# Adjacency labels as bf16, memsets as carriers of waits, and other slot tables in a four-model graph kernel

## The diff under test

ScalarE converts the labels of a tail to bf16 in a tile of its own (`adjB`, one for each of the two sets of tail buffers), and VectorE compares that tile. The next load of labels waits for the conversion instead of the compares. The one-column copies of VectorE become one-column memsets. All slot numbers differ; the diff is cut to those of the feed-forward part, the main attention, the counts and the exponentials.

```diff
-FF1_AT = (80, 89, 222, 231)
-GELU_AT = (71, 96, 312, 342)
-GH_AT = (88, 176, 376, 417)
-GL_AT = (174, 337, 380, 403)
-FF2_AT = (303, 328, 536, 557)
-FF2_LOW_AT = (385, 535, 577, 580)
+FF1_AT = (20, 21, 142, 189)
+GELU_AT = (94, 114, 390, 439)
+GH_AT = (209, 213, 428, 453)
+GL_AT = (102, 322, 334, 438)
+FF2_AT = (242, 302, 477, 503)
+FF2_LOW_AT = (419, 452, 515, 526)
...
-M_SCORES, M_T, M_MAX, M_EXP = 394, 424, 406, 571
-M_ET, M_ET_COPY, M_RECIP = 625, 654, 646
-M_AGG, M_HP, M_N1_RS, M_HN = 676, 704, 870, 838
-M_HT, M_HT_COPY, M_HTH, M_HTL = 995, 1044, 1067, 1119
+M_SCORES, M_T, M_MAX, M_EXP = 329, 459, 437, 524
+M_ET, M_ET_COPY, M_RECIP = 546, 668, 624
+M_AGG, M_HP, M_N1_RS, M_HN = 629, 726, 743, 911
+M_HT, M_HT_COPY, M_HTH, M_HTL = 961, 1092, 1120, 1087
-COUNT_AT = (64, 159, 416, 436)
-TREE_AT = (391, 439)
+COUNT_AT = (107, 131, 447, 456)
+TREE_AT = (426, 467)
+G3_LABELS = 7
...
-G2_EXP = (1492, 1726, 1961, 2060)
+G2_EXP = (1537, 1800, 1989, 2057)
...
+                self.adjB = sb("adjB" + tag, [P, G, P], BF16)[:, :, :]
...
-                    sp.wait_ge(*work[0].oh_ready(Seg(it, 2, r - 1), 2))
+                    sp.wait_ge(*work[0].adjB_ready(Seg(it, 2, r - 1), 1))
...
+                if h == G3_LABELS:
+                    act.wait_ge(*w.adjT_loaded(q, 1))
+                    if not w.first(it, s):
+                        act.wait_ge(*w.oh_ready(Seg(it, 2, s - 1), 2))
+                    act.activation(w.adjB[:, :, :], w.adjT[:, :, :], ACT.Copy).then_inc(w.adjB_ready.sem, 1)
...
-                dve.tensor_copy(idleV[:, 1 + i:2 + i], idleV[:, 0:1])
+                dve.memset(idleV[:, 1 + i:2 + i], 0.0)
...
-                        dve.wait_ge(*w.adjT_loaded(q, 1))
+                        dve.wait_ge(*w.adjB_ready(q, 1))
...
-                        i = dve.tensor_scalar(w.oh[:, v, :, :], w.adjT[:, :, :], k * (NLAB // 2) + v, None,
+                        i = dve.tensor_scalar(w.oh[:, v, :, :], w.adjB[:, :, :], k * (NLAB // 2) + v, None,
                                               ALU.is_equal)
```

More of the change, by code:

```diff
@@ L30 @@
 MASKED = -1e30
-FF1_AT = (80, 89, 222, 231)
-GELU_AT = (71, 96, 312, 342)
-GH_AT = (88, 176, 376, 417)
-GL_AT = (174, 337, 380, 403)
-FF2_AT = (303, 328, 536, 557)
-FF2_LOW_AT = (385, 535, 577, 580)
-M_N2, M_N2_RS, M_XN, M_XB, M_X1 = 160, 125, 202, 257, 196
-M_LN0, M_LN0_RS, M_Z0, M_MASK, M_DIAG = 4, 98, 55, 168, 179
-M_SCORES, M_T, M_MAX, M_EXP = 394, 424, 406, 571
-M_ET, M_ET_COPY, M_RECIP = 625, 654, 646
-M_AGG, M_HP, M_N1_RS, M_HN = 676, 704, 870, 838
-M_HT, M_HT_COPY, M_HTH, M_HTL = 995, 1044, 1067, 1119
@@ L73 @@
-G2_SUM = (1268, 1464, 1719, 1908)
-G2_LEAKY = (1327, 1507, 1821, 1931)
-G2_MAX = (1387, 1511, 1843, 1997)
-G2_EXP = (1492, 1726, 1961, 2060)
[L77 to L84, removed]
+FF1_AT = (20, 21, 142, 189)
+GELU_AT = (94, 114, 390, 439)
+GH_AT = (209, 213, 428, 453)
@@ new lines @@
+GL_AT = (102, 322, 334, 438)
+FF2_AT = (242, 302, 477, 503)
+FF2_LOW_AT = (419, 452, 515, 526)
+M_N2, M_N2_RS, M_XN, M_XB, M_X1 = 173, 86, 250, 281, 207
+M_LN0, M_LN0_RS, M_Z0, M_MASK, M_DIAG = 0, 55, 125, 247, 140
+M_SCORES, M_T, M_MAX, M_EXP = 329, 459, 437, 524
[4 more added lines that the diff above has]
+TREE_AT = (426, 467)
+N_AT = (340, 836, 2238)
+N_RS = (335, 874, 2184)
@@ new lines @@
+N_Z = (416, 840, 2279)
+N_ZT = (443, 947, 2260)
+N_ZT_COPY = (442, 1012, 2387)
+G3_LABELS = 7
+G1_MASK = 251
+G1_V = (471, 476, 478, 482)
+G1_V_COPY = (495, 518, 530, 562)
+G1_SCORES, G1_T, G1_MAX, G1_EXP = 510, 646, 549, 648
+G1_ET, G1_ET_COPY, G1_RECIP, G1_AGG, G1_ELU_EXP, G1_ELU = 627, 688, 680, 639, 696, 829
+G2_V = (1001, 1017, 1018, 1028)
+G2_V_COPY = (1034, 1056, 1095, 1106)
+G2_BT, G2_BT_COPY = 1037, 1125
+G2_SUM = (1322, 1533, 1757, 1957)
+G2_LEAKY = (1353, 1556, 1849, 1988)
+G2_MAX = (1391, 1567, 1869, 1995)
@@ L86 @@
+G2_EXP = (1537, 1800, 1989, 2057)
+G2_ET = (1517, 1748, 1963, 2109)
+G2_ET_COPY = (1599, 1825, 2049, 2075)
+G2_AGG = (1691, 1885, 2064, 2127)
+G2_AGG_COPY = (1803, 1991, 2058, 2105)
+G2_BACK, G2_X3 = 2141, 2208
+G3_CNT, G3_CNT_COPY, G3_RES = 2236, 2318, 2372
+G3_OUT = (2312, 2321, 2373, 2374)
+G3_SUM = (2376, 2384)
 PIECES_AT = ((-3, 60), (-3, 270), (-1, 330), (0, 40), (0, 260), (1, 60), (1, 260), (2, 60), (3, 60), (4, 60), (5, 60), (6, 60))
@@ L386, in build @@
             w.neg1_ready = tail_signal(w, "neg1_ready")
+            w.adjB_ready = tail_signal(w, "adjB_ready")
             w.q_bn = tail_signal(w, "q_bn", 3)
@@ L1027, in main @@
                         dve.wait_ge(*i_aw0(0, i_aw0.per))
-                    dve.tensor_copy(idleV[:, 6:7], idleV[:, 0:1])
+                    dve.memset(idleV[:, 6:7], 0.0)
                     for g in range(GM):
@@ L1040, in main @@
                     dve.wait_ge(*t_ready(c.n, 1))
-                    dve.tensor_copy(idleV[:, 7:8], idleV[:, 0:1])
+                    dve.memset(idleV[:, 7:8], 0.0)
                     for g in range(GM):
@@ L1105, in tail @@
                     dve.wait_ge(*w.t1_ready(q, 1))
-                    dve.tensor_copy(idleV[:, 8:9], idleV[:, 0:1])
+                    dve.memset(idleV[:, 8:9], 0.0)
                     for g in range(G):
```

## The computation

```python
# x: (64, 128, 256) f32; adj: (64, 128, 128) int32 of 0 and 1
h = relu(layernorm(x)); x = x + gat_transformer(h, adj)  # 3 layers: attention, norm, 256->1024->256 GELU, norm
h = relu(layernorm(x)); x = x + elu(softmax(mask(leaky(e_i + e_j))) @ (h @ W))
h = relu(layernorm(x)); x = x + relu(eight_head_attention(h, adj))
h = relu(layernorm(x))
out = h + einsum('bni,doi->bno', h, weights)             # last model
out = out + take(bias, adj, axis=0).sum(axis=2)          # bias: (16, 256), one row per label
x = x + out
```

## The kernel as it stood

| | |
|---|---|
| median of 3 runs | 2111.98 us (2111.18 to 2114.19) |
| profiled execution | 2110.2 us, span 2108.5 us |
| TensorE matmuls | 1898.5 us busy (90%) |
| VectorE | 1661.1 us (79%) |
| ScalarE | 1575.2 us (75%) |
| GpSimd | 910.2 us (43%) |
| 900 to 1100 us of the span | TensorE 183.13, VectorE 166.39, ScalarE 155.79 us busy |
| 2000 to 2050 us | TensorE 29.36, VectorE 40.28, ScalarE 30.21 us busy |

### Profiler output for the unedited kernel

One profiled execution on the slowest core, in us unless ns is written; L12 is line 12 of the kernel. 1 busy time (PEld: TensorE's weight loads), 2 busy tenths in 40 slices (PEclk: granted clock), 3 DMA queues, 4 the chain that ended last, 5 costly groups with the idle time before them and its releaser, 6 DMA issues.

```text
span 2108.5 us, 44544 instructions
## 1 busy us (share of the span) xinstructions
PE 1898.5 (90%) x14821; PEld 1767.1 (84%) x14821; DVE 1661.1 (79%) x5361; ACT 1575.2 (75%) x4082; POOL 910.2 (43%) x863
## 2 busy tenths in 40 slices
PE   4999899989999999998999989998999999999754
PEld 4999789988898898987989888998889888898643
DVE  7766878787788977788877887878777898777775
ACT  3777597877879678786878869787787968788463
POOL 2545544454434454354434544444444455444300
PEclk9999999999999999999999999999999999999966
DMA  3301010110001111010101101011010111001011
GB/s 111 102 21 31 6 47 22 57 38 25 27 21 59 36 35 36 26 45 28 46 21 44 51 7 45 21 59 36 25 46 11 56 31 47 21 31 41 15 47 40
DMA packets 69494, 79.96 MB, mean 38 GB/s; under 512 B 4380, under 2 KB 59780, under 8 KB 69252
## 3 DMA queue, kind: packets, MB, share of 16 engines
q1 hardware_dynamic: 68864, 76.62, 11.5%
q10 hardware_dynamic: 388, 0.29, 0.1%
HBM read 68.24 MB, written 8.65 MB: 36 GB/s over the span
## 4 chain that ended last, share of the span: by engine, by line
issue 34%; POOL 20%; DVE 17%; PE 14%; ACT 13%; POOLq 0%; DVEq 0%; ACTq 0%
POOL gl L761 12%; POOL rstd L722 5%; PE ps L1464 4%; ACT u L903 4%; PE ps L1317 2%; DVE st L974 2%; PE ps L1483 2%; ACT gf L938 2%; DVE u L1080 2%; DVE z L986 2%; DVE u L1090 2%; ACT z L909 1%; POOL xt L733 1%; ACT L938 1%; PE ps L1498 1%
## 5 line engine op out<-in xcount | busy, mean ns | idle before, releaser
L761 POOL TENSOR_TENSOR gl<-gf,gh 128x512 fp32r<-128x512 f32 x384 | 518.2, 1362 | 194.9 <-ACT gh L950 194.9
L722 POOL TENSOR_TENSOR rstd<-mv,mhalf 128x2 f32<-128x2 f32 (+1 forms) x269 | 208.3, 781 | 696.7 <-DVE mv L980 696.7
L1464 PE MATMUL ps<-hTh,W1h 128*128 128x256 f32 x1536 | 339.1, 303 | 11.1 <-ACT gf L938 11.1
L938 ACT ACTIVATE gf<-ps,cols 128x256 f32<-128x256 f32 x768 | 314.9, 477 | 44.0 <-PE ps L1464 37.9
L1464 PE MATMUL ps<-hTl,W1h 128*128 128x256 f32 x1536 | 313.9, 287 | 0.0
L1464 PE MATMUL ps<-hTh,W1l 128*128 128x256 f32 x1536 | 313.8, 286 | 0.0
L1483 PE MATMUL ps<-W2h,gh 128*128 128x258 f32 x1536 | 273.6, 300 | 3.7 <-DVE wx L1001 2.0
L1464 PEld LDWEIGHTS ps<-hTh,W1h 128*128 128x128 f32 x1536 | 240.6, 194 | 13.7 <-issue 9.8
L1483 PE MATMUL ps<-W2l,gh 128*128 128x258 f32 x1536 | 247.0, 283 | 0.0
L950 ACT ACTIVATE gh<-gf 128x512 fp32r<-128x512 f32 x384 | 234.3, 634 | 10.5 <-issue 7.9
L1464 PEld LDWEIGHTS ps<-hTh,W1l 128*128 128x128 f32 x1536 | 242.1, 193 | 0.0
(11 more groups left out here) (237 smaller groups left out, 4116.2 us busy)
## 6 DMA issues: line engine op xcount, KB each, us to landing
u<-target_rows SPq DMA_DIRECT2D x60, 512.0 KB, 4.1
xc<-in_x_dram SPq DMA_DIRECT2D x64, 128.0 KB, 4.0
xt<-in_x_dram SPq DMA_DIRECT2D x16, 512.0 KB, 4.8
out_dram<-V SPq DMA_DIRECT2D x15, 512.0 KB, 3.2
u<-in_L_gnn_W_dram SPq DMA_DIRECT2D x12, 512.0 KB, 3.8
adjM<-in_adj_dram SPq DMA_DIRECT2D x32, 128.0 KB, 2.1
adjT<-in_adj_dram SPq DMA_DIRECT2D x15, 256.0 KB, 4.2
xc<-target_rows SPq DMA_DIRECT2D x4, 512.0 KB, 3.9
```

Source lines behind the costliest of these rows:

```text
L722: pool.tensor_tensor(rstd[i][:, :], mv[i][:, :, 1], mhalf[:, 0:ng[i]], ALU.pow).then_inc(out_ready.sem, 1)
L761: pool.tensor_tensor(gl[:, (FP * o + p) % NS, :], gf[:, (FP * o + p) % NG, :], gh[:, (FP * o + p) % NS, :].bitcast(F32), ALU.subtract).the ...
L938: i = act.activation(gf[:, (FP * o + p) % NG, c * CM:(c + 1) * CM], ps[:, FF1 + p % 2, c * CM:(c + 1) * CM], ACT.Gelu, bias=b1T[:, l, 2 * ...
L1464: ins = pe.matmul(ps[:, FF1 + p % 2, c % 2 * CM:(c % 2 + 1) * CM], w[:, l, k, c * P:(c + 1) * P], v[s % 2][:, k, :], start=(i == 0 and k = ...
```

## A guess before measuring

TensorE, busy 1898.5 of 2108.5 us, was taken to set the time, losing short waits; a third of 58.9 us, some 20 us, less about 4 us for ScalarE gave 16 us: 2096 us, between 2064 and 2121 us.

## Timing with the edit

The edit saved 1.8% of the run time.

The changed kernel takes 2072.74 us (2071.48 to 2078.25, 4 runs) against 2112.77 us (2111.18 to 2114.19, 4 runs) beside it: a ratio of 0.9821, 95% interval 0.9803 to 0.9839, some 38 us faster (40 us by the two medians). The prediction was 2096 us.

The account below looks back on a forecast made before the run.

Parts of the forecast that it names:

- VectorE's saving: On VectorE, busy 1661.1 us: about 50 us less work from cheaper compares, plus a few microseconds from memset carriers.
- 50 us from the compares: VectorE's 240 integer label compares, 427 ns each, were to fall to an estimated 220 ns with bf16 operand and result.
- a few from the carriers: VectorE's one-column copies that carry waits, 154 ns each: memsets have no read and may give back a few microseconds.
- the share that comes through: In TensorE's waits on VectorE: only a third of 58.9 us, some 20 us, was to come through as time saved.
- three of TensorE's waits that name VectorE: TensorE's waits for aggregated rows (24.6 us), normalised tail rows (18.8 us) and normalised main rows (15.5 us), 58.9 us together.
- 4 us for ScalarE: Cost of 16 label conversions on ScalarE, 715 ns each, 11.4 us, early in a tail's first slot; about 4 us charged.
- The order: New slot tables: first GELU chunk's rounding moves behind second GELU and exponential, main-row transposes behind third feed-forward chunk; no gain credited.
- a late rounding: Risk that late GELU rounding starves the second feed-forward product: 0.2 us more in each of 96 segments, about 2116 us.
- ScalarE's table loads: On ScalarE: runs of GELU and exponential stay grouped as before, so the table loads keep their number.

## Looking back

### Why the prediction had the direction and less than half the size

**Main cause.** The kernel became 38 us faster (ratio 0.9821) mainly because the eight-fold compares of the first tail of each iteration became shorter. (A tail is four graphs in the last three models; an iteration is twelve slots with two tails.) Behind these compares TensorE waited, and after the longer waits its next matmuls ran at half clock. With int32 compares put back everywhere the kernel took 2095.27 us, 24 us of the 38; put back in the first tail alone, with the conversion kept, 2091.86 us, some 21 us; in the second tail alone 2075.78 us, within the intervals no change. Of the 22.8 us that the span grew with int32 compares everywhere, 17.9 us are TensorE's busy time for the same matmuls and 4.9 us its idle time.

**VectorE's saving was right in sum, by luck.** The forecast was 50 us from the compares and a few from the carriers, and VectorE's busy time fell by 53.5 us, from 1661.1 to 1607.6 us. But it was 1635.5 us with the int32 compares put back, so that these gave 28 us and not 50, and 1626.7 us with the copies put back, so that the memsets gave 19 us and not a few; the new slot tables alone gave the remaining 7 us (1654.5 us). A compare was put at 220 ns; its mean went from 427 to 314 ns, and eight in a row from 2.95 to 1.88 us, 134 ns each. The Trainium skill, "VectorE: DVE Perf Modes", section "What auto-detection actually checks", says that an operation with a single source takes a mode for two elements a cycle when source and destination lie in SBUF and their outermost dimensions are even or equal, and the mode for four when all of them are also 16 bits wide with step 1. From these rates at 0.96 GHz, which the same page of the Trainium skill has in its section "Side-by-side: where the cycles go for N=2048 bf16", one estimates 133 ns less for 512 columns. The trace agrees, with the 134 ns.

**The step that failed is the share that comes through.** The prediction took a third of the 58.9 us of three of TensorE's waits that name VectorE, 20 us, less 4 us for ScalarE: 16 us, where 38 were measured. Those names are the wrong sum. With the new code alone on the old tables the same three waits were still 58.9 us together, and the kernel was 16 us faster. In the slot where the first tail's counts end, a compare delays the tail's maxima on VectorE, these the exponential on ScalarE, and this a transpose on TensorE: the wait, in one iteration 2.31 us with int32 compares and 1.18 us with bf16 (1.85 and 1.19 us on average of six), is filed under ScalarE. And a wait costs more than its length: after the 2.31 us the granted clock fell to 0.50 and the slot's 167 matmuls took 25.11 in place of 23.34 us. In the six middle iterations the clock fell 13 times in the kernel before, 7 times with int32 compares in the changed kernel, and once in the changed kernel. Over the whole kernel TensorE's work shrank from 1898.5 to 1880.2 us with the same matmuls, half of the 37.2 us that the span lost, and the sum had no term for it. The Trainium skill, "TensorE: Matmul & The Clock Gate", section "HAM oscillation — how this bites in real kernels", describes the same loss with longer waits, for DMA: they let TensorE go cold, and the next matmuls run slow. The trace agrees on the loss, with the 0.50 behind the wait, and has it behind shorter waits too, here of 2.25 to 2.31 us.

**An average over the tails hid two cases.** The compares of the second tail lie in slots where TensorE is busy 23.06 of 23.70 us, and cost next to nothing in either form. Those of the first tail lie beside the first norm of new rows, where TensorE idled 6.9 of 32.0 us. VectorE is no fuller there (27.10 of 32.0 us, against 20.57 of 23.70 us); what differs is that TensorE waits. The two slots of an iteration that hold the first tail's counts took 45.28 us with int32 compares and 42.45 us with bf16, 2.8 us less for the 2.1 us that 16 compares save. Of the 2.8 us only 1.1 are shorter waits (TensorE idle 5.8 and 4.7 us); 1.7 us are the same matmuls taking less time (39.5 and 37.8 us). So about half of the saved VectorE time came through as such, and the clock added more than that.

**The order had no term of its own, only a risk.** It was expected to add nothing, or to cost time by a late rounding. The new slot tables alone took 2101.3 us against 2108.91, 7.6 us faster, all of it shorter waits: TensorE's busy time stayed at 1898.5 us. The new code alone on the old tables took 2092.58 us, 16 us faster, which happens to be the forecast's sum for both. Together they give 38, so by the medians the tables and the code are worth some 14 us more together than apart (about 6 us either way), by the profiled executions 7 us (37.2 against 9.4 and 20.8). These 7 us are nearly all TensorE's busy time, which the tables alone left as it was, the code alone cut by 11.8 us and both cut by 18.3. One place where the two meet is the last of the twelve slots, where the first tail's counts end: it grew from 28.35 to 31.01 us by the tables alone, while others shrank, and the new code brought it to 27.98 us. Which of the moved instructions makes the code worth more was not tried, and the shares given above for the compares and the memsets hold for the new tables. The late rounding as such was not run by itself; two slots did grow by 2.0 us with the new tables, and four shrank by 1.5 to 3.1 us.

**Two smaller steps.** The memsets were put at a few microseconds; with the copies put back the kernel took 2080.06 us, 9 us more. ScalarE's table loads were expected to keep their number, and they did: 221 in both kernels, though 14 of them moved from the tails' exponentials to those of the main attention. The conversions, 628 ns each, were charged with about 4 us; the first and second tails with int32 compares and the conversion kept lose about as much together (26 us) as all tails do without it (24 us), so no such cost is visible, but with intervals of some 4 us either way it is not excluded.

### What to carry to other kernels

Price a saving slot by slot: a shorter instruction is worth up to its length where its engine runs without a pause ahead of a TensorE wait (here 1.1 of 2.1 us), and next to nothing where TensorE is busy anyway; the total of the waits that name the engine tells neither. Where the granted clock falls behind the waits, add the matmuls at half clock to their price: here that was the larger part, 1.7 of 2.8 us in the two slots. And a saving and a new order should be measured apart and together, since here the new order made one slot longer, and only the cheaper instruction made it short again.

### What the runs showed of the hardware

A one-column memset between two dependent instructions takes 59 ns in place of the copy's 154 ns, and its record starts 0.03 us after that of the instruction behind it (1005.09 and 1005.06 us in one place), so the lengths of the two can't be added; 9 us for some 416 carriers is 0.02 us each. The granted clock reacted to waits that are close in length: 2.31 us of idle time was followed by 0.50, 1.18 us was not. The length of one wait alone does not decide it. With int32 compares the slot where the first tail's counts end has two such waits of TensorE, and the first of them is 2.25 to 2.28 us long in all six iterations; the clock fell behind it in three of them, and in the other three not before the second wait, then of 2.29 to 2.31 us. The one fall in these six iterations of the changed kernel came at a wait of 1.78 us.
